# Four layers with attention and two expert stages on one core: every stage restructured, from the projection to the lists of two experts

## The edit

All stages but `output_projection` and `gate_and_shared` are written anew:

- 1: `xn` and its transpose have two buffers, all batches are unrolled, the work of one stands between that of the others. The large buffers of the attention need no clearing any more.
- 2: keys stand folded like the queries (`kT [P, S]`, head h in rows 32h to 32h+31). Each product of scores (L580) and of maxima (L556) takes only the 32 rows of its head; two neighbouring ones are of the heads 0 and 1, the two behind them of 2 and 3. The product by v (L596) is cut into halves of 256 queries, put behind each pair of score products, two steps later than the scores. There are 8 slots of exponentials instead of 4. The maxima run 3 steps ahead of where they stood, their transposes are copied by ACT, and SP writes them into the rows 30 and 31 of the queries. SP also clears the results' buffer and a new buffer of slots in memory, spread over the units.
- 4, 5: the keys are written folded, so the two copies fall away, and so does the last `MATCH_REPLACE8`. POOL splits the weights of the last stage here, and SP loads the weights of all stages to come.
- 6: five groups of rows are gathered ahead, four groups of results may be under way, PSUM banks and buffers are doubled, indices are used where they stand.
- 7, 8: one stage, `combine_and_attend`, of a pipeline over chunks. PE makes the sum of six rows by a product with the identity (six fp32 products of 512 columns a chunk).
- 9, 10: one stage, `feed_and_experts`. w_d is multiplied into w_ff2 once. In place of all 8 experts for all tokens, each token's row is written by POOL into the lists of its two experts (64 indirect transfers into `slots`, in two sets of lists). 78 tiles of 128 list rows follow, each with one expert, whose number PE and SP load into a register from a table in SBUF: per tile SP loads the rows, PE makes gate and up together (four products of 512 columns, L2177 to L2180, one of them the bias), turns hidden rows, multiplies down, DVE copies the result, and POOL writes it to its token's place by an indirect transfer. At the end the two results of a token are loaded and added with their weights.

The number of maxima products, of score products and of exponentials stays as it was. The core of the diff:

```diff
def attend, TensorE
-                    last = e.matmul(bank[:], qT[u % NG][:, i * P:(i + 1) * P],
-                                    kT[u % NG][:, h, c * 512:(c + 1) * 512], start=True, stop=True)
+                    r = slice(h * R, (h + 1) * R)
+                    last = e.matmul(bank[:], qT[u % NG][r, i * P:(i + 1) * P],
+                                    kT[u % NG][r, c * 512:(c + 1) * 512], start=True, stop=True)
-                    last = e.matmul(scores[:, n % 2, j, :],
-                                    kT[g][:, h, kt * P:(kt + 1) * P], qT[g][:, hf * QH:(hf + 1) * QH],
-                                    start=True, stop=True)
+                    r = slice(h * R, (h + 1) * R)
+                    last = e.matmul(scores[:, n % 2, j, :], kT[g][r, kt * P:(kt + 1) * P],
+                                    qT[g][r, hf * QH:(hf + 1) * QH], start=True, stop=True)
-                    last = e.matmul(ctxp[h * R:(h + 1) * R, :], vaug[g][:, kt, h, :],
-                                    probs[:, (2 * k + h // 2) % 4, h % 2, :],
-                                    start=(kt == 0), stop=(kt == 7))
+                    last = e.matmul(ctxp[h * R:(h + 1) * R, q], vaug[g][:, kt, h, :],
+                                    probs[:, (2 * k + h // 2) % SLOTS, h % 2, q],
+                                    start=(kt == 0 and part == 0), stop=(kt == 7), skip_group_check=True)
...
the order of a step, TensorE
-                        score_step(b, 2 * k)
-                        events_to(k + 0.25)
-                        score_step(b, 2 * k + 1)
-                    events_to(k + 0.6)
-                    if k:
-                        values_step(b, k - 1)
-                    events_to(k + 1)
+                    score_step(b, 2 * k, first)
+                    events_to(k + 0.5)
+                    if (k - 2) % 8 == 0:
+                        values_half(b, k - 2, 0, first)
+                    values_half(b, k - 2, 1, first)
+                    score_step(b, 2 * k + 1, first)
+                    events_to(k + 1)
+                    if (k - 1) % 8:
+                        values_half(b, k - 1, 0, first)
...
the maxima folded in: VectorE before, SyncE after
-                    q = qT[u % NG][:, at * 512:(at + 1) * 512]
-                    dve.tensor_tensor(q, f32(q), bank[:], ALU.add).then_inc(tp_free, 1)
+                    for h in range(GH):
+                        sp.dma_start(
+                            f32(qT[u][h * R + 30:h * R + 32, :]).rearrange("l (i q) -> l i q", i=TB),
+                            f32(mT[u % 2][h * 2 * TB:(h + 1) * 2 * TB, :])).then_inc(m_in, 16)
...
def pick_slots
+                    if r < CAP // 8 - 1:
+                        s.do(dve.match_replace(b[:], out[:, r * 8:(r + 1) * 8], a[:], 0.0))
+        @block.gpsimd
+        def _(pool):
+            t["w7"]["do_split"](pool)
...
def routed_experts, GpSimd
-                if not last:
-                    gather(g + 1, 1 - i, before + 1)
-                if before:
-                    scatter(g - 1, 1 - i, before - 1)
-                if last:
-                    scatter(g, i, before)
-            gather(0, 0, 0)
+            for g in range(AHEAD):
+                gather(g)
+            for g in range(NGR):
+                scatter(g)
+                if g + AHEAD < NGR:
+                    gather(g + AHEAD)
...
def combine, VectorE, and def combine_and_attend, TensorE
-                for k in range(CH):
-                    last = dve.reduce_sum(ysum[:, i % 2, k, :], yk[:, i, k, :].rearrange("p (s d) -> p d s", s=K0),
-                                          X_AXIS)
+                for s in range(K0):
+                    last = e.matmul(ps[0][:], t["ident"][:], yk[:, c % YB, :, s * D:(s + 1) * D],
+                                    start=(s == 0), stop=(s == K0 - 1))
+                last.then_inc(summed, 1)
...
def experts_of_two and def feed_and_experts, TensorE
-                        for bank, wt in ((2, gate), (3, upw)):
-                            terms = ((0, xh), (0, xl), (1, xh))
-                            for j, (part, rows) in enumerate(terms):
-                                m = e.matmul(ps[bank + 2 * (u % 2)][:], wt[part][:, x, n * P:(n + 1) * P],
-                                             rows[:, i, :], start=(j == 0), stop=(j == len(terms) - 1))
+                expert[n] = e.value_load(whose_i[0:1, s, j:j + 1], min_val=0, max_val=E1 - 1)
+            def gate_up(n):
+                at = bass.ds(expert[n] * W, W)
+                bank = ps[2 + n % 2][:]
+                e.wait_ge(xls, n + 1)
+                if n >= 2:
+                    e.wait_ge(hd, n - 1)
+                elif n == 0:
+                    e.wait_ge(kown, (FIRST_LATE - 1) * KEY_STEPS + 1)
+                stand_alone(e)
+                e.matmul(bank, one2[:], brow[:, bass.ds(expert[n] * BROW, W)], start=True, stop=False)
+                e.matmul(bank, xh[:, n % 2, :], w_high[:, at], start=False, stop=False)
+                e.matmul(bank, xl[:, n % 2, :], w_high[:, at], start=False, stop=False)
+                e.matmul(bank, xh[:, n % 2, :], w_low[:, at], start=False, stop=True).then_inc(up, 1)
+            def load_tile(s, j):
+                n = s * TPS + j
+                at = sp.value_load(begin_i[0:1, s, j:j + 1], min_val=0, max_val=SLOT_ROWS - P)
+                if n >= XB:
+                    sp.wait_ge(xturned, n - XB + 1)
+                    sp.wait_ge(dest_r, n - XB + 1)
+                sp.dma_start(xg[:, n % XB, :], t["slots"][bass.ds(at, P), :]).then_inc(xld[n % XB], 16)```

**The order on PE in the attention.** Before: PE in a step; `akT0` and `aqT0` are the unit in work, `akT1` and `aqT1` the one whose maxima are made, `psum<-probs,vaug0` is the product by v; a REGISTER_ALU takes no part in the work.

```order
L526 REGISTER_ALU
L529 MATMUL psum<-aqT0,akT0 128x512 x2
L494 REGISTER_ALU
L507 MATMUL psum<-akT1,aqT1 128x512
L542 MATMUL psum<-probs,vaug0 32x512 x4
L492 REGISTER_ALU
L507 MATMUL psum<-akT1,aqT1 128x512
```

More of the change, by code:

```diff
@@ L623, in _ @@
-            with a.Fori(0, B - 1) as b:
-                batch(b, False)
-            batch(B - 1, True)
+                    while turns and ring.events[turns[0]][0] < k + (1 if n % 2 else 0.5):
+                        operands(b, ring, turns.pop(0))
+                    if n % 2 == 0 and k % 8 == 1 and (k > 1 or not first):
+                        context(b, k // 8 - 1)
+                if last:
+                    context(b, 2 * NG - 1)
+            for n, x in enumerate(first_ring.events):
+                if x[1] in "QKM":
+                    operands(0, first_ring, n)
@@ L1149, in routed_experts @@
[L1149 to L1159 removed]
+        GT, EG = GT5, EG5
@@ L1228, in body @@
[L1228 to L1238 removed]
+                        out=t["ybuf"],
+                        out_offset=bass.IndirectOffsetOnAxis(ap=dsti[:, g * GT + k:g * GT + k + 1], axis=0),
@@ L2254, in network @@
+            for c in range((LS - 1) * CPS, NC):
+                add_pairs(c)
 def network(nc, t):
```

2388 lines of the change are left out of this document (1348 added, 1040 removed).

## The program it belongs to

```
x = x + attention16(layernorm(x))      # 16 heads of 8 numbers, key length 1024,
    # scores = q k / sqrt(8) - 2 (j - P)^2 / Z^2, P and Z = 1024 sigmoid(...) for each query and head
    # probs = softmax(scores); ctx = probs @ v; ctx @ wo + bo
x = x + experts64(layernorm(x))
    # scores = softmax(x @ gate_w.T); the 6 best of 64 experts a token; each expert takes at most
    # 64 tokens, those that come first; y = w2 (silu(w1 x) * w3 x), 88 hidden; weighted sum of the
    # 6 results; plus one shared expert of 176 hidden for every token
x = x + linear_block(layernorm(x))
    # h = ln1(x); q = softmax over 32 numbers of a head; k = softmax over the tokens;
    # context = k.T v; x1 = x + q context wo + bo; x2 = x1 + gelu(ln2(x1) w_ff1) w_ff2; x2 @ w_d + b_d
x = x + experts8(layernorm(x))
    # router: softmax over 8 experts, the 2 best, their weights normalised to 1
    # y = down (silu(gate x + gate_b) * (up x + up_b)) + down_b, 256 hidden
```

## Where the time went without the edit

| | us |
|---|---|
| median of the runs | 1983.96 |
| span of the profiled execution | 1977.9 |
| PE busy | 1562.8 (79%) |
| DVE busy | 1303.5 (66%) |
| ACT busy | 806.1 (41%) |
| POOL busy | 344.8 (17%) |
| mean granted clock of PE | 0.876 |

### One profiled run, no edit

How to read it: one execution, slowest core, us unless ns; L and a number is a source line. 1 busy time by engine, 2 the same in 40 slices (tenths; PEclk the granted TensorE clock), 3 DMA queues, 4 the chain that set the end, 5 groups by cost and what they waited for, 6 DMA issues and landing times. The chain is left out here.

```text
span 1977.9 us, 27765 instructions
## 1 busy us (share of the span) xinstructions
PE 1562.8 (79%) x8393; PEld 1008.6 (51%) x8393; DVE 1303.5 (66%) x2889; ACT 806.1 (41%) x979; POOL 344.8 (17%) x522
## 2 busy tenths in 40 slices
PE   4579999999999999999986804530077687999998
PEld 2245555455554555555544503420055466888887
DVE  3668888788887888788807893319754344666665
ACT  1123666566665666666673300000043333333432
POOL 0422111111111111110012203530410230000000
PEclk9867999999999999999998855555578898999999
DMA  2051000000000000000000105527000000000000
GB/s 55 0 206 50 1 1 1 2 1 1 1 1 2 1 1 1 1 1 1 1 10 22 53 11 119 129 58 289 15 0 0 1 0 1 6 7 11 6 5 11
DMA packets 38686, 53.75 MB, mean 27 GB/s; under 512 B 6032, under 2 KB 23808, under 8 KB 38555
## 3 DMA queue, kind: packets, MB, share of 16 engines
q1 hardware_dynamic: 35995, 47.62, 7.0%
q0 software_dynamic: 2560, 4.55, 1.4%
HBM read 32.93 MB, written 20.97 MB: 27 GB/s over the span
## 5 line engine op out<-in xcount | busy, mean ns | idle before, releaser
L657 DVE TENSOR_REDUCE mx<-psum 128x1 f32<-128x512 f32 x1024 | 649.1, 685 | 144.8 <-PE psum L507 144.5
L611 ACT ACTIVATE probs<-psum 128x1024 f32<-128x1024 f32 x512 | 505.1, 1024 | 312.6 <-PE psum L529 312.5
L507 PE MATMUL psum<-akT,aqT 128*128 128x512 f32 x1024 | 403.4, 446 | 5.6 <-ACT akT L592 4.7
L529 PE MATMUL psum<-aqT,akT 128*128 128x512 f32 x1024 | 331.6, 407 | 7.7 <-issue 6.2
L507 PEld LDWEIGHTS psum<-akT,aqT 128*128 128x128 f32 x1024 | 185.6, 194 | 235.9 <-DVE mx L657 160.0
L542 PE MATMUL psum<-probs,vaug 128*32 128x512 f32 x2048 | 272.8, 605 | 0.8 <-ACT probs L611 0.4
L529 PEld LDWEIGHTS psum<-aqT,akT 128*128 128x128 f32 x1024 | 186.7, 190 | 81.4 <-ACT probs L611 28.4
L2146 ACT ACTIVATE sil<-psum,moe_bg 128x512 f32<-128x512 f32 x128 | 88.0, 688 | 205.8 <-PE psum L2100 205.7
L2235 DVE SCALAR_TENSOR_TENSOR hid<-psum,moe_bu,sil 128x512 f32<-128x512 f32 x128 | 95.9, 750 | 86.4 <-ACT sil L2146 82.9
L464 POOL CAST akT<-kstage 32x512 fp32r<-32x512 f32 x120 | 73.3, 611 | 323.1 <-ACT kstage L595 317.7
L2084 PEld LDWEIGHTS psum<-down,hid 128*128 128x128 f32 x1024 | 123.6, 192 | 6.9 <-issue 1.5
(11 more groups left out here) (276 smaller groups left out, 2147.4 us busy)
## 6 DMA issues: line engine op xcount, KB each, us to landing
pick_rows<-zeros SPq DMA_DIRECT2D x48, 256.0 KB, 3.7
yk<-pick_rows SPq DMA_DIRECT2D x8, 1536.0 KB, 8.7
token_rows<-xrow SPq DMA_DIRECT2D x8, 512.0 KB, 2.8
w1b<-in_w1T SPq DMA_DIRECT2D x8, 352.0 KB
w3b<-in_w3T SPq DMA_DIRECT2D x8, 352.0 KB
w2b<-in_w2T SPq DMA_DIRECT2D x8, 352.0 KB
X<-in_x SPq DMA_DIRECT2D x4, 512.0 KB, 7.7
out<-acc SPq DMA_DIRECT2D x8, 256.0 KB, 2.3
```

Source lines behind the costliest of these rows:

```text
L507: last = e.matmul(bank[:], qT[u % NG][:, i * P:(i + 1) * P], kT[u % NG][:, h, c * 512:(c + 1) * 512], start=True, stop=True)
L529: last = e.matmul(scores[:, n % 2, j, :], kT[g][:, h, kt * P:(kt + 1) * P], qT[g][:, hf * QH:(hf + 1) * QH], start=True, stop=True)
L611: a.activation(probs[:, n % 4, :, :], scores[:, n % 2, :, :], ACT.Exp)\
L657: dve.reduce_max(mx[:, i, h, c:c + 1], bank[:], X_AXIS).then_inc(tp_free, 1)
```

## A guess before measuring

PE was taken to bound attention and the dense experts, POOL's transfers and DVE to weigh on routed experts and combining. Savings of 38 + 181 + 5 + 44 + 65 + 52 = 385 us from 1983.96 gave 1599 us, range 1500 to 1760.

## On the chip

The edit saved 18.5% of the run time.

The changed kernel takes 1614.35 us in the median of four runs (1606.03 to 1629.39), against 1983.18 for the kernel before on the same chip: 0.8147 of its time, 95% interval 0.8106 to 0.8188. Run again on another chip it took 1604.03 us (six runs, 1597.09 to 1620.13), 0.8116 (0.8085 to 0.8147). The forecast was 1599, the range 1500 to 1760.

What follows compares the result with a forecast made beforehand.

Steps and rivals of the forecast that it cites:

- The step of the attention: Attention: a step falls from 3.05 to 2.65 us, bounds 2.55 and 3.3; 724 us against 904.7, saving 181.
- the rival of 2410 us: Attention: quarter-height products neither overlap nor keep the granted clock; 5.9 us a step at 1.2 GHz, about 2410 us; chance 0.03.
- Tiling: Attention: four mode changes a step instead of two; the step stays DVE's if a change costs under 0.1 us.
- Projection: First stage: clears and their DVE stall go, batches overlap; 84 us against 122.5, saving 38, bounds 75 and 105.
- Slots: Slots stage: two folding copies and one replacement fewer, saving 5 us; POOL's weight splitting gives bounds of -5 and +8.
- Shared ports: DVE and POOL lock each other out: projection's 11.7 us stall goes; splitting in stage 5 could cost 12.8 us.
- Routed experts: Routed experts: 64 POOL transfers of 1.29 us, 7 to land and 3: 93 us against 136.9, saving 44.
- Combining and linear attention: Merged stage: sums move to PE, eight chunks of 14.5 us; 150 us against 215, saving 65, bounds 130 and 185.
- Tiles: Last stage: 3.0 us a tile, bounds 2.2 and 4.5; 80 rounds take 240 us.
- rows don't overlap: Attention rival: products of different row quarters run one after the other, 3.3 us a step, 1753 us; chance 0.15.
- the register load: Last-stage rival: each tile's load keeps PE still 1.5 us more than the 1.0 forecast, 1719 us; chance 0.12.
- Both loops at their floors: Rival: attention steps at 2.55 us and last-stage tiles at 2.2, 1511 us; chance 0.22.

Runs made afterwards that it cites:

- the second series: The changed kernel, unchanged, run again on another chip as the yardstick: 1604.03 us (six runs), 0.8116 of the kernel before.

## Afterwards

### Why the prediction held, point by point

The main mechanism held: products of different row quarters overlap, PE's part of an attention step falls below DVE's, and the step becomes DVE's. The stages' windows show that the combining stage (-88.9) and the lists of two experts (-100.4) brought what they did; no experiment takes either back, so which part of them brought how much is not shown.

- *What bounds each stage*: right for the attention's quiet step (DVE, once four quarters overlap), and in part for the routed experts, where POOL's 64 transfers are 83 of 116 us. The feed-forward's time was right (122 forecast, 121.5 measured).
- *The step of the attention*, "I take 2.65, since PE's waits for three banks don't all fit": the term that was mis-sized, 2.90 measured, which is some 60 of the 68 us. The others are the start (54.3 us, 52 forecast) and the last unit (49.0, 44 forecast). The 2.90 is made of 2.39 for a quiet step, 0.13 for the turns of results (20.2 / 8 = 2.52), 0.25 for the turns of queries, keys and maxima, and 0.13 for the clock: at the upper level the steps have a mean of 2.77 (2.80 in the second series, so the last two shares are good to 0.03), and the 65 us at the lower one carry the rest. The forecast had a turn as 0.15 us of PE's time in a mean in which PE has slack. It should have been laid into the half step where it stands: there it waits for a bank with the product by v behind it, and DVE has no maxima in store to bridge it. Moving it gave 13 us at full clock; what the rest of its cost hangs on is open. Already before, shows 3.05 us of a quiet step while the mean was 803 / 237 = 3.39; that difference was in the windows and was read over.
- *The clock* was held for a matter of all or nothing (the rival of 2410 us). The stage before stood at 0.99 and the forecast kept that. It fell to 0.95, in ten stretches, in a kernel whose PE waits more often for DVE and ACT. No run here says which wait brings a dip.
- *Tiling.* The rule of the Trainium skill ("TensorEngine Tiling (Array Packing)", Key Properties) that a change of mode drains the engine agrees with the 0.14 us that a pair of changes costs here; it is hidden, as DVE needs 1.20 us a half step and PE 1.00 (0.43 and 0.57). The speed-up of 3.07 for four row quarters in the Trainium skill's "TensorE: Matmul & The Clock Gate" (Part 3) isn't reached in this setting: four products take 0.43 us until the product by v may start (706.86 to 707.29), against 4 x 0.24 before, 2.2 times. At DVE's pace the difference costs nothing.
- *Projection*: right, 81.8 against 84. *Slots*: right, 5.3 us less from barrier to barrier (43.0 from 48.3); POOL's 12.7 us of splitting beside the search held up nothing, MAX8 stays at 2.29 us. The gate stage before it is 3 us longer (119.6 against 116.6), for which no cause was looked for.
- *Shared ports*: the case of the earlier trace rows came back where the forecast did not look, beside the clear of 128x5120. The rule of the Trainium skill ("SBUF — State Buffer", Who interferes with whom) is borne out by 5.05 and 11.27 against 1.11 us for the same four instructions.
- *Routed experts*: 83 us of transfers right (1.25 to 1.29 apart), 10 us of waits wrong: 33. Twelve are the late signal behind 20 gathers, which the run with two groups ahead takes away; two runs of gathers won 5 of them. Some 4 stand beside runs of four gathers. Another 12 stand ahead of the last three groups of results, when no gather is left: POOL needs 5.2 us for four transfers, while PE, ACT and DVE bring a group every 8.6 us. The last 7 are the landing, as forecast. For the chain of PE, ACT and DVE the forecast had no term. In the timeline of the changed kernel:

```profile
1119.12 0.98 POOL L1272 DMA_INDIRECT pick_rows<-yo,dsti  x1 [5.37 <-issue]
```

- *Combining and linear attention*: 126.1 where 150 was taken, below the lower bound of 130. The chunk took less than 14.5 us, 11.6 from one sum on PE to the next: PE's 100 us in 126 leave only 26 for filling and emptying, and its clock rose to 0.93 from 0.65.
- *Tiles*: mis-sized, 3.0 us forecast, 1.91 in steady state, below the lower bound of 2.2. The register load that was put at 1.0 us is hidden. The first 30 tiles take 3.1 us: in them POOL has 24 sends of slots of the last three chunks to make between the results, 54 x 1.29 = 70 of 93 us, and the late signals fall there, 18.5 us at the silu alone. The sends were in the order and were missed. That they set the pace is argued from these rows; no run takes them away. The two errors offset each other in part: 185 us for the tiles against 240.
- *The rivals*: "rows don't overlap" is refuted by the start times, "the register load" by its run. "Both loops at their floors" came true in the steady tiles only.

### What to carry to other kernels

In this kernel a step of two engines with few buffers between them cost more than the larger of their two means (2.77 us at full clock, where DVE's floor is 2.4): lay each rare instruction into the half step where it stands, and ask what waits behind it in its queue that doesn't need what it waits for. A change that gives an engine slack may also take its clock; count the time at either level before and after. And an engine that is off the path (POOL's run of gathers, its clear) is best placed by what it meets, since moving it moves the collision too.

### What was not expected of the hardware

- While POOL sends transfers one right behind the other, signals of PE's finished products can reach the other engines late: 12 us in a run of 20 gathers, 2.7 us in one of 12 (products end at 1027.5, silu starts at 1030.11 in the run with two runs of gathers), 0.04 us where POOL had stopped (1044.24 and 1044.28). ACT and SP, which wait for the same signal, start at the same 1063.43. It is not every signal: that of the transposes that end at 1045.62, in the seventh of 20 gathers, reaches ACT at 1045.66. Nor is it gathers alone: among the first 30 tiles of the last stage, where scatters to two places follow each other, the silu starts up to 3.1 us late, and 0.04 us behind its product where they are spaced out. What holds the signal is open.
- A load of a register from SBUF on PE's sequencer takes 0.30 us and runs beside the products.
- Four products of 32 rows, in four quarters, start within 0.01 us of each other; in two quarters the second pair starts 0.34 us later.
